# Cross-attention and feed-forward on one core: block moves from three queues instead of two

## The chip, the core and the metric

The kernel runs on one core of a Trainium2 chip. A core has five engines that run their own instruction streams and meet at semaphores: TensorE (PE, with its weight loads as PEld), VectorE (DVE), ScalarE (ACT), GpSimd (POOL) and SyncE (SP). SP, ACT and POOL can also issue DMAs, which move data beside the engines; 16 DMA engines work for the core. The metric is the device time of one execution in microseconds. A program of one core has one span and one granted TensorE clock, here 0.983 of full speed over the span.

## The reference

The inputs are M (512 x 512), x (6250 x 256), a mask (512 x 6250) and the weights. In short:

```python
q = (M @ Wq.T).reshape(e, h, dh).transpose(1, 0, 2)
kv = x @ Wkv.T + bkv
k, v = jnp.split(kv, 2, axis=-1)          # then split by head, 8 heads of 64
sim = jnp.einsum('hid,hjd->hij', q, k) * dh ** (-0.5)
sim = jnp.where(mask, sim, -1000000000.0)
attn = jax.nn.softmax(sim, axis=-1)
out = jnp.einsum('hij,hjd->hid', attn, v)
out = out.transpose(1, 0, 2).reshape(e, h * dh)
out = out @ Wo.T + bo
m = layer_norm(out + M)
ffn = jax.nn.relu(m @ W1.T + b1) @ W2.T + b2
z = layer_norm(ffn + m)
```

512 queries attend to 6250 keys in 8 heads; an output projection, a normalisation, a feed-forward part of width 2048 and a second normalisation follow.

## The kernel before

**Tiling.** The 6250 keys are worked off in 7 chunks of 896 (the last one is padded), the 8 heads in 4 pairs of two, the 512 queries in 4 tiles of 128. So the attention loop has 28 pairs of heads, each with 4 tiles. Matrices are split into a high and a low part, and most products are summed from three matmuls (high by high, low by high, high by low). The softmax is an online one: a running maximum per query, exponentials against it, and a correction factor alpha for what was summed before.

**One pair.** For each tile t PE makes the scores of both heads (step S, L890) in the PSUM tile `slot`; DVE adds the mask and takes the running maximum into `prob` (L734, it writes `negmax`); ACT takes the exponential (step E, L579). The matmul of the probabilities with the values needs the keys on the partitions, so the probabilities must be transposed. DVE transposes 32 x 32 blocks into `st` (step X, L745); what is left is to carry each block row of 32 partitions to another group of 32 partitions. That is done by DMAs, the block moves `pt<-st`: 16 for each half g of `st` (two tiles), from group a of 32 partitions to group b = (a + turn) mod 4, 32 x 896 floats or 112 KB each. A pair has two halves, so 32 block moves; the kernel has 896.

**Who issues them.** In step M SP issues the 12 moves of turns 0, 1 and 2 of a half (L387), in step B ACT the 4 of turn 3 (L631). All 16 raise the same semaphore `landed` of the buffer, and whoever needs the half waits for `PAIR_LANDED`: DVE before it writes that half of `st` again one pair later (step X with even t, L742), and PE before the product with the values two pairs later (step W, L938).

**What else runs beside it.** Step K makes the next pair's keys on PE, H copies them out on ACT (`k_raw`, L602), and L on POOL splits them into `k_hi` and `k_lo` (L486, L489). The next pair's first scores wait for `k_lo` (semaphore `klo_done`, L881). Step Z is the correction of a finished pair: POOL takes `drop` (L461) and keeps `negmax_old`, ACT makes alpha (L635), POOL scales `total` and `acc` with it (L467 to L472). Step J converts the next chunk's x on POOL (L499, L501), in two halves in pair 2 of a chunk. In pair 3 POOL lowers the next chunk's mask (L442). Step F and A add the product of a pair to `acc`. V makes the values on PE, and ACT copies them out (L588). C copies `outT_sb` on ACT (L610).

**What sets the order.** The order is written by hand: the table `ROUNDS` has a line for each pair of a chunk and in it a string for each tile, and every engine walks through the same list of steps and does those that are its own. `FIRST` replaces the first two pairs of the first chunk. `chunk_schedule` turns the words into steps; a step M1 or B1 in the first tile belongs to the pair before. An engine never runs a later step of its own ahead of an earlier one.

Of the kernel before, what the change touches and what calls it, by code (L numbers as in the profile page):

```python
# [41 lines left out]
LANES = P // QUAD  # L42
PAIR_LANDED = 16 * QUAD * QUAD

# [24 lines left out]
)  # L69
# [5 lines left out]
    ('S U2 E0 E1 X M1 R0',  # L75
     'S E0 E1 Z K H L X B1',
     'S U3 E0 E1 U4 X M0 Q',
     'S U5 E0 E1 U6 X B0'),
    ('S U7 V0 E0 V1 E1 X M1',
     'S E0 E1 Z K H L X B1',  # L80
     'S V2 E0 V3 E1 X M0',
     'S E0 V4 E1 X B0'),
)


def chunk_schedule(first, last):

    out = []
    for p in range(PAIRS):
        for t in range(QT):  # L90
            for word in (FIRST if first and p < len(FIRST) else ROUNDS)[p][t].split():
# [6 lines left out]
                elif kind == "X":  # L98
                    step = (kind, p, t - 1) if t else (kind, p - 1, QT - 1)
                elif kind == "V":  # L100
                    step = (kind, 0, i)
                elif kind == "N":
                    if last:
                        continue
                    step = ("V", 1, i)
                elif kind == "U":
                    step = (kind, 0, i)
                elif kind in "WC":
                    step = (kind, p - 2, i)
                elif kind in "FA":  # L110
                    step = (kind, p - 3, i)
                elif kind in "KHL":
                    step = (kind, p + 1, i)
                elif kind in "MB":
                    step = (kind, p - i, i)
                elif kind == "Z":
                    step = (kind, p - 1, i)
# [5 lines left out]
    if last:  # L123
        a, b = PAIRS - 2, PAIRS - 1
        out.extend([("F", 1, 0), ("A", 1, 0), ("N", 1, 0)])
        out.extend([("X", b, 3), ("M", b, 1), ("B", b, 1), ("Z", b, 0), ("I", b, 1), ("O", b, 1)])
        out.extend([("G", 0, 0), ("T", 0, 0), ("D", 0, 0)])
        out.extend([*(("W", a, kt) for kt in range(3)), ("G", 1, 0), ("T", 1, 0), ("D", 1, 0)])
        out.extend([*(("W", a, kt) for kt in range(3, KT)), ("C", a, 0), ("Y", 0, 0), ("F", a, 0), ("A", a, 0), ("N", a, 0)])
        out.extend([("Y", 0, 1), ("Y", 0, 2), ("Y", 0, 3), ("G", a, 0), ("T", a, 0), ("D", a, 0)])  # L130
        out.extend([*(("W", b, kt) for kt in range(KT)), ("C", b, 0), ("Y", 1, 0), ("F", b, 0), ("A", b, 0), ("N", b, 0)])
        out.extend([("Y", 1, 1), ("Y", 1, 2), ("Y", 1, 3), ("G", b, 0), ("T", b, 0), ("D", b, 0)])
        out.extend([("Y", 2, t) for t in range(QT)])
# [3 lines left out]
def build(nc, x, mask, mt, mn, wq, wk, wv, bk, bv, wo, bo, w1, b1, w2, b2, out):  # L137
    with ExitStack() as ctx:
# [100 lines left out]
        xposed = sem("xposed")  # L239
        landed = [sem(f"landed{b}") for b in range(4)]  # L240
        v_filled, v_copied = sem("v_filled"), sem("v_copied")
        f_filled, acc_added = sem("f_filled"), sem("acc_added")
# [110 lines left out]
        def _(sp):  # L353
# [16 lines left out]
            def body(c, sched, parity):  # L370
                for kind, p, i in sched:
                    if kind == "M":
# [10 lines left out]
                        sp.wait_ge(xposed, written)  # L383
                        for turn in (0, 1, 2):
                            for a in (0, 2, 1, 3):
# [45 lines left out]
        def _(pool):  # L431
# [20 lines left out]
            def body(c, sched, parity):  # L452
# [4 lines left out]
                for kind, p, i in sched:  # L457
                    if kind == "Z":
# [11 lines left out]
                        if is_past(n, PAIRS):  # L470
                            pool.wait_ge(acc_added, n - PAIRS + 1)
                        nc.gpsimd.tensor_tensor(by_head(acc[:, own]), by_head(acc[:, own]), per_head(alpha, own), ALU.mult).then_inc(acc_scaled, 1)  # L472
                    if kind == "U" and i % 2 == 1:
                        own = i // 2
# [69 lines left out]
        def _(act):  # L544
# [26 lines left out]
            def body(c, sched, parity):  # L571
                for kind, p, i in sched:
# [42 lines left out]
                    if kind == "B":  # L615
# [12 lines left out]
                        for turn in (3,):  # L628
                            for a in (0, 2, 1, 3):
                                b = (a + turn) % QUAD  # L630
# [52 lines left out]
        def _(dve):  # L683
# [28 lines left out]
            def body(c, sched, parity):  # L712
                final = isinstance(c, int) and c == CHUNKS - 1
                for kind, p, i in sched:
# [24 lines left out]
                    if kind == "X":  # L739
                        g, t2 = i // 2, i % 2  # L740
                        if t2 == 0 and is_past(n, 1):
                            dve.wait_ge(landed[move_buf(p - 1, g)], PAIR_LANDED * moves(c, p - 1))  # L742
                        for h in range(2):
                            dve.wait_ge(exp_done, U * n + 2 * i + h + 1)
# [8 lines left out]
                    if kind == "N":  # L753
# [4 lines left out]
                        nc.vector.tensor_tensor(by_head(acc[:, p]), by_head(acc[:, p]), per_head(inv, p), ALU.mult).then_inc(norm_ready, 1)  # L758
                    if kind == "D":
                        dve.wait_ge(aohi, p + 1)  # L760
# [52 lines left out]
        def _(pe):  # L813
# [58 lines left out]
            def body(c, sched, parity):  # L872
                banks = bank_plan(c, sched)
                for step in sched:
# [56 lines left out]
                    if kind == "W":  # L931
                        if i == 0:
# [4 lines left out]
                            for g in range(2):  # L937
                                pe.wait_ge(landed[move_buf(p, g)], PAIR_LANDED * moves(c, p))  # L938
                        if p == 0:
                            pe.wait_ge(v_copied, KT * c + i + 1)  # L940
# [146 lines left out]
```

## Time and profile before

| | us |
|---|---|
| three runs | 675.67, 677.04, 677.51 |
| median | 677.04 |
| profiled execution, its span from the first to the last instruction | 675.9 |

The profile gives no device time of the profiled execution other than its span; the span lies inside the spread of the three runs.

| engine | busy us | share of the span |
|---|---|---|
| PE | 628.5 | 93% |
| PEld | 393.6 | 58% |
| DVE | 548.6 | 81% |
| ACT | 363.6 | 54% |
| POOL | 255.3 | 38% |

The busy share is a mean over stages that differ: set-up up to about 35 us, the attention loop up to about 550, and the projection and feed-forward behind it. DMA issues do not count as busy time of the engine that issues them; they show as rows of SPq and ACTq. PE's matmuls are pipelined and their ends are modelled, so a row of PE that follows the one before it without a gap is what counts, more than its length. A number in brackets behind a row of a timeline is the idle time of that engine just before it, with the instruction that ended it.

### The profile page before, as it was taken

To read this page: it belongs to the slowest core of one execution; us is meant where nothing else is said; L and a number is where in the kernel's file an instruction comes from. 1 tells how busy PE (TensorE), PEld (TensorE's weight loads), DVE (VectorE), ACT (ScalarE), POOL (GpSimd) and SP (SyncE) were. 2 spreads that over 40 slices of the span, in tenths; PEclk is the share of its full clock that TensorE was granted. 3 is DMA by queue.
4 is the path that set the end of the run, shared out by engine and by line. 5 is a ranking of instruction groups with operands and counts; after the bars stand their busy time and mean duration, and the time that the engine had idled before them with its cause. 6 is when DMAs were issued, how large, how long until landed. Compare 5 with 4: busy or idle time off the path is not lost.

```text
span 675.9 us, 10712 instructions
## 1 busy us (share of the span) xinstructions
PE 628.5 (93%) x3382; PEld 393.6 (58%) x3382; DVE 548.6 (81%) x797; ACT 363.6 (54%) x659; POOL 255.3 (38%) x312
## 2 busy tenths in 40 slices
PE   4999999999999999999999999999998786999996
PEld 3775565545565565655555566555654344688884
DVE  4889999999999999899999999899998826333334
ACT  5576566566665566556665565556564313333332
POOL 3662632264224632164226522363212405422224
PEclk9899999999999999999999999999999798899999
DMA  8079889888898899888997999888787981033221
GB/s 286 11 204 224 219 206 257 215 202 219 232 224 202 214 216 244 209 204 210 238 237 182 221 228 232 207 217 213 197 201 182 264 243 67 32 97 99 90 87 62
DMA packets 56099, 128.30 MB, mean 190 GB/s; under 512 B 15856, under 2 KB 20976, under 8 KB 55792
## 3 DMA queue, kind: packets, MB, share of 16 engines
q1 hardware_dynamic: 45296, 101.97, 59.2%
q10 hardware_dynamic: 10752, 25.70, 14.0%
q8 instruction: 25, 0.41, 0.3%
q14 instruction: 26, 0.21, 0.1%
HBM read 23.80 MB, written 1.05 MB: 37 GB/s over the span
## 4 chain that ended last, share of the span: by engine, by line
PE 55%; DVE 16%; SPq 11%; issue 5%; DMA 4%; ACT 4%; POOL 3%; ACTq 2%; DVEq 0%; POOLq 0%
PE tail L944 14%; PE slot L890 12%; SPq L387 10%; DVE st L745 7%; PE slot L1002 7%; PE slot L997 7%; PE tail L816 6%; PE slot L816 6%; DVE prob L734 4%; DMA pt<-st 2%; ACT prob L579 2%; PE tail L953 2%; ACTq L631 2%; DMA wq_raw<-in_wq 1%; PE slot L848 1%
## 5 line engine op out<-in xcount | busy, mean ns | idle before, releaser
L579 ACT ACTIVATE prob<-prob,negmax 128x896 f32<-128x896 f32 x224 | 233.6, 1043 | 199.0 <-DVE negmax L734 192.0
L734 DVE CUSTOM_DVE_ANT_0 prob<-slot,lower,negmax_old 128x896 f32<-128x896 f32 x224 | 246.2, 1135 | 24.8 <-PE slot L890 24.6
L745 DVE STREAM_TRANSPOSE st<-prob 128x896 f32<-128x896 f32 x224 | 235.3, 1089 | 11.5 <-DMA pt<-st 11.3
L944 PE MATMUL tail<-pt,val 128*64 128x512 f32 x784 | 183.9, 606 | 5.9 <-ACT outT_sb L610 4.7
L944 PEld LDWEIGHTS tail<-pt,val 128*64 128x64 f32 x784 | 51.5, 138 | 100.7 <-issue 93.7
L890 PE MATMUL slot<-k_hi,q_hi 64*128 64x448 f32 x448 | 94.6, 416 | 8.2 <-DVE negmax L734 4.3
L890 PEld LDWEIGHTS slot<-k_hi,q_hi 64*128 64x128 f32 x448 | 42.7, 184 | 75.6 <-issue 67.7
L890 PE MATMUL slot<-k_hi,q_lo 64*128 64x448 f32 x448 | 83.4, 364 | 0.0
L890 PE MATMUL slot<-k_lo,q_hi 64*128 64x448 f32 x448 | 83.1, 363 | 0.0
L467 POOL TENSOR_TENSOR total<-total,alpha 128x8 f32<-128x8 f32 x28 | 5.8, 207 | 186.1 <-ACT alpha L635 186.1
L489 POOL TENSOR_TENSOR k_lo<-k_raw,k_hi 128x896 fp32r<-128x896 f32 x27 | 57.1, 2114 | 3.9 <-POOL k_hi L486 0.2
L442 POOL TENSOR_SCALAR lower<-mask_raw 128x896 bf16<-128x896 uint8 x28 | 27.2, 971 | 49.7 <-DVE negmax L734 39.3
L890 PEld LDWEIGHTS slot<-k_hi,q_lo 64*128 64x128 f32 x448 | 43.3, 185 | 3.1
L890 PEld LDWEIGHTS slot<-k_lo,q_hi 64*128 64x128 f32 x448 | 43.2, 186 | 1.3
L524 POOL TENSOR_TENSOR hid_lo<-hid,hid_hi 128x512 fp32r<-128x512 f32 x15 | 20.6, 1371 | 61.6 <-DVE hid_hi L800 61.6
L816 PE MATMUL tail<-wv_hi,x_hi 128*128 128x512 f32 x98 | 35.7, 445 | 6.7 <-ACT val L588 6.6
L579 ACT ACTIVATION_READ_ACCUMULATOR prob<-prob,negmax 128x1 f32 x224 | 41.8, 187 | 0.0
L816 PE MATMUL slot<-x_hi,wk_hi 128*128 128x448 f32 x112 | 33.4, 380 | 8.2 <-ACT x_hi L554 8.2
L800 DVE CAST hid_hi<-hid 128x512 fp32r<-128x512 f32 x15 | 6.4, 427 | 33.3 <-ACT hid L670 33.3
L816 PE MATMUL slot<-x_lo,wk_hi 128*128 128x448 f32 x112 | 32.2, 369 | 0.0
L816 PE MATMUL slot<-x_hi,wk_lo 128*128 128x448 f32 x112 | 32.1, 368 | 0.0
L461 POOL TENSOR_TENSOR drop<-negmax,negmax_old 128x8 f32<-128x8 f32 x28 | 5.7, 205 | 66.3 <-ACT prob L579 65.8
(127 smaller groups left out, 846.0 us busy)
## 6 DMA issues: line engine op xcount, KB each, us to landing
pt<-st SPq DMA_DIRECT2D x672, 112.0 KB, 3.1
pt<-st ACTq DMA_DIRECT2D x224, 112.0 KB, 3.4
w_raw<-in_w SPq DMA_DIRECT2D x32, 256.0 KB, 2.8
x_raw<-in_x SPq DMA_DIRECT2D x13, 448.0 KB, 4.2
mask_raw<-in_mask SPq DMA_DIRECT2D x7, 448.0 KB, 4.8
mt_raw<-in_mt SPq DMA_DIRECT2D x2, 512.0 KB, 7.2
wo_raw<-in_wo SPq DMA_DIRECT2D x1, 1024.0 KB, 6.6
m_res<-in_mn SPq DMA_DIRECT2D x1, 1024.0 KB, 5.4
```

Source lines behind the costliest of these rows:

```text
L387: sp.dma_start(pt[LANES * b:LANES * b + LANES, buf, a], st[LANES * a:LANES * a + LANES, i, b]).then_inc(landed[buf], 16)
L442: nc.gpsimd.tensor_scalar(lower[:, t], mask_raw[:, t], -1.0, -BIG, ALU.add, ALU.mult).then_inc(lower_ready, 1)
L489: nc.gpsimd.tensor_tensor(kst[1][:, p % 2], k_raw[:], kst[0][:, p % 2], ALU.subtract).then_inc(klo_done, 1)
L524: nc.gpsimd.tensor_tensor(hid_split(i + j, j, 1), hid[:, j], hid_split(i + j, j, 0), ALU.subtract).then_inc(hidlo, 1)
L579: nc.scalar.activation(unit, unit, ACT.Exp, bias=negmax[:, p, u:u + 1], scale=-1.0, accum_out=psumrow[:, p, u:u + 1]).then_inc(exp_done, 1)
L734: nc.vector.tensor_tensor_reduce(out=prob[:, i % 2, h].rearrange("p (b n) -> p b n", b=2), in0=slot[:, j, :, :HALF], in1=lower[:, i].rearr ...
L745: nc.vector.transpose(st[:, g].rearrange("p b (h k) (t i) -> p h k b t i", h=2, t=2)[:, h, :, :, t2], prob[:, i % 2, h].rearrange("p (k b ...
L816: last = nc.tensor.matmul(dst, stationary(a, k), moving(b, k), start=(n == 0), stop=(n == len(terms) - 1))
L890: last = nc.tensor.matmul(slot[:, j, b, :HALF], q2[qa][rows(h), p, P * i:P * i + P], key_half(p, b, kb)[rows(h)], start=(part == 0), stop= ...
L944: last = nc.tensor.matmul(outT[DH * h:DH * h + DH], val[:, val_at(i, parity ^ (p < 0)), head(p, h)], moving, start=(i == 0), stop=(i == KT ...
L997: last = nc.tensor.matmul(slot[:, 2, j], w12[a][:, j, k], mT2[b][:, k], start=(i == 0), stop=(i == len(terms) - 1))
L1002: last = nc.tensor.matmul(slot[:, t // 2, t % 2], hid_split(n, j, a)[:, P * t:P * t + P], w2_split(n, j, b), start=first and i == 0, stop= ...
```

## The change

The block moves are shared out anew. SP keeps turns 0 and 1 (8 moves of a half), ACT keeps turn 3 (4 moves), and turn 2 (4 moves) goes to POOL, in a new step D. D0 stands at the end of the last tile of a pair, behind B0; D1, which belongs to the pair before, stands in the second tile behind Z and K and ahead of H and L. POOL's moves raise a semaphore of their own, `pool_landed`, and both DVE and PE now wait for it beside `landed`. The former DVE step D is renamed AL. ACT and POOL go through the source groups in the order 2, 0, 3, 1, SP in the order 0, 2, 1, 3, so that the queues start in opposite halves of the partitions.

```diff
-PAIR_LANDED = 16 * QUAD * QUAD
+PAIR_LANDED = 16 * QUAD * (QUAD - 1)
+POOL_LANDED = 16 * QUAD
...
     ('S E0 V5 E1 W0 W1 X M1',
-     'S E0 V6 E1 Z K H J0 L X B1',
+     'S E0 V6 E1 Z K D1 H J0 L X B1',
      'S E0 E1 F W2 W3 W4 A X R1 M0',
-     'S E0 E1 W5 W6 C X B0 J1 I'),
+     'S E0 E1 W5 W6 C X B0 D0 J1 I'),
...
+        pool_landed = [sem(f"pool_landed{b}") for b in range(4)]
...
-                        for turn in (0, 1, 2):
+                        for turn in (0, 1):
                             for a in (0, 2, 1, 3):
                                 b = (a + turn) % QUAD
                                 sp.dma_start(pt[LANES * b:LANES * b + LANES, buf, a],
...
+                    if kind == "D":
+                        n, buf = pair_no(c, p), move_buf(p, i)
+                        pool.wait_ge(wv_lo, 1)
+                        if n == 0:
+                            pool.wait_ge(wk_lo, 2)
+                        if n < 2:
+                            pool.wait_ge(q_filled, PAIRS if n else 1)
+                        if n >= 2:
+                            pool.wait_ge(pv_done, KT * (n - 1))
+                        pool.wait_ge(xposed, 2 * (QT * n + 2 * i + 2))
+                        for turn in (2,):
+                            for a in (2, 0, 3, 1):
+                                b = (a + turn) % QUAD
+                                pool.dma_start(pt[LANES * b:LANES * b + LANES, buf, a],
+                                               st[LANES * a:LANES * a + LANES, i, b]).then_inc(pool_landed[buf], 16)
...
                         for turn in (3,):
-                            for a in (0, 2, 1, 3):
+                            for a in (2, 0, 3, 1):
...
                             dve.wait_ge(landed[move_buf(p - 1, g)], PAIR_LANDED * moves(c, p - 1))
+                            dve.wait_ge(pool_landed[move_buf(p - 1, g)], POOL_LANDED * moves(c, p - 1))
...
                                 pe.wait_ge(landed[move_buf(p, g)], PAIR_LANDED * moves(c, p))
+                                pe.wait_ge(pool_landed[move_buf(p, g)], POOL_LANDED * moves(c, p))
```

POOL, in pair 2 of a chunk, from the scaling of `acc` with alpha to the second half of x, before the change:

```order
L472 TENSOR_TENSOR acc<-acc,alpha 128x512 [waits acc_added]
L499 CAST x_hi<-x_raw 128x2x448 [waits filled1,x_in,v_filled,zeroed]
L501 TENSOR_TENSOR x_lo<-x_raw,x_hi 128x2x448 [waits xhi_ready]
L486 CAST k_hi<-k_raw 128x896 [waits drained1,zeroed]
L489 TENSOR_TENSOR k_lo<-k_raw,k_hi 128x896 [waits khi_done,zeroed]
L499 CAST x_hi<-x_raw 128x2x448 [waits x_in,zeroed]
L501 TENSOR_TENSOR x_lo<-x_raw,x_hi 128x2x448 [waits xhi_ready]
```

The first two x rows are J0, the last two J1. The same place of POOL after the change (the line numbers are those of the changed file):

```order
L474 TENSOR_TENSOR acc<-acc,alpha 128x512 [waits acc_added]
L488 DMA pt<-st 32x896 [waits xposed,pv_done,wv_lo_s]
L488 DMA pt<-st 32x896 x3
L516 CAST x_hi<-x_raw 128x2x448 [waits filled1,x_in,v_filled,zeroed]
L518 TENSOR_TENSOR x_lo<-x_raw,x_hi 128x2x448 [waits xhi_ready]
L503 CAST k_hi<-k_raw 128x896 [waits drained1,zeroed]
L506 TENSOR_TENSOR k_lo<-k_raw,k_hi 128x896 [waits khi_done,zeroed]
L488 DMA pt<-st 32x896 [waits xposed,pv_done,wv_lo_s]
L488 DMA pt<-st 32x896 x3
L516 CAST x_hi<-x_raw 128x2x448 [waits x_in,zeroed]
L518 TENSOR_TENSOR x_lo<-x_raw,x_hi 128x2x448 [waits xhi_ready]
```

Four DMA issues (D1) now stand between `acc` and the splits of x and k, and four more (D0) between `k_lo` and the second half of x. In the other pairs D1 stands in the same way between `acc` and `k_hi`.

DVE, at the transpose of a pair's third tile, which is the first to write the second half of `st` again, before the change:

```order
L734 ISA prob,negmax<-slot,lower,negmax_old 128x896 [waits filled2,xposed,zeroed]
L734 ISA negmax 128x1
L745 STREAM_TRANSPOSE st<-prob 128x7x4x32 [waits exp_done,landed1]
L745 STREAM_TRANSPOSE st<-prob 128x7x4x32 [waits exp_done]
L734 ISA prob,negmax<-slot,lower,negmax_old 128x896 [waits stats_kept,lower_ready,filled0,xposed,zeroed]
```

And after it:

```order
L751 ISA prob,negmax<-slot,lower,negmax_old 128x896 [waits filled2,xposed,zeroed]
L751 ISA negmax 128x1
L763 STREAM_TRANSPOSE st<-prob 128x7x4x32 [waits exp_done,pool_landed1,landed1]
L763 STREAM_TRANSPOSE st<-prob 128x7x4x32 [waits exp_done]
L751 ISA prob,negmax<-slot,lower,negmax_old 128x896 [waits stats_kept,lower_ready,filled0,xposed,zeroed]
```

The order of DVE's instructions stays as it was; the transpose waits for one semaphore more.

## Rows read from the trace of the kernel before

**Rows 1.** Stretches: length, busy PE, PEld, DVE, ACT, POOL; clock, DMA share, GB/s.

```profile
330.00:400.00 70.00, 67.59 (x388) 39.29 (x384) 65.56 (x97) 42.68 (x81) 28.34 (x36) 1.00 0.88 223
...
540.00:676.00 136.00, 121.16 (x516) 89.79 (x512) 55.26 (x88) 42.35 (x67) 41.19 (x48) 0.95 0.32 98
```

**Rows 2.** The page's chain that ended last, by engine and by line.

```profile
PE 55%; DVE 16%; SPq 11%; issue 5%; DMA 4%; ACT 4%; POOL 3%; ACTq 2%; DVEq 0%; POOLq 0%
PE tail L944 14%; PE slot L890 12%; SPq L387 10%; DVE st L745 7%; PE slot L1002 7%; PE slot L997 7%; PE tail L816 6%; PE slot L816 6%; DVE prob L734 4%; DMA pt<-st 2%; ACT prob L579 2%; PE tail L953 2%; ACTq L631 2%; DMA wq_raw<-in_wq 1%; PE slot L848 1%
```

**Rows 3.** The list of waits: total us, times, longest.

```profile
POOL total L467 <- ACT alpha L635: 186.1, 22, 9.2
...
DVE st L745 <- DMA pt<-st: 11.3, 18, 2.2
...
PE slot L890 <- DVE negmax L734: 4.3, 7, 2.0
PEld slot L890 <- POOL k_lo L489: 4.2, 5, 0.9
```

**Rows 4.** Timeline of SP's queue, 290 to 400 us: start, length, instruction, count.

```profile
367.07 32.68 SPq L387 DMA_DIRECT2D pt<-st  x48
```

**Rows 5.** Timeline of PE, 329 to 404 us, [idle before, releaser].

```profile
329.26 0.47 PE L890 MATMUL slot<-k_hi,q_hi 64*128 64x448 f32 x2
...
335.37 0.37 PE L890 MATMUL slot<-k_hi,q_lo 64*128 64x448 f32 x2
...
347.42 0.47 PE L890 MATMUL slot<-k_hi,q_hi 64*128 64x448 f32 x2
...
350.00 0.73 PE L816 MATMUL tail<-wv_hi,x_hi 128*128 128x512 f32 x2 [1.10 <-ACT val L588]
...
366.93 0.47 PE L890 MATMUL slot<-k_hi,q_hi 64*128 64x448 f32 x2
...
369.23 3.65 PE L944 MATMUL tail<-pt,val 128*64 128x512 f32 x16 [0.81 <-ACT outT_sb L610]
...
385.00 0.47 PE L890 MATMUL slot<-k_hi,q_hi 64*128 64x448 f32 x2 [0.51 <-DVE negmax L734]
...
403.16 0.48 PE L890 MATMUL slot<-k_hi,q_hi 64*128 64x448 f32 x2
```

**Rows 6.** Timeline of POOL, 326 to 403 us.

```profile
342.72 2.12 POOL L489 TENSOR_TENSOR k_lo<-k_raw,k_hi 128x896 fp32r<-128x896 f32 x1
349.55 0.20 POOL L461 TENSOR_TENSOR drop<-negmax,negmax_old 128x8 f32<-128x8 f32 x1 [4.72 <-ACT prob L579]
...
364.72 2.10 POOL L489 TENSOR_TENSOR k_lo<-k_raw,k_hi 128x896 fp32r<-128x896 f32 x1
...
380.93 2.13 POOL L489 TENSOR_TENSOR k_lo<-k_raw,k_hi 128x896 fp32r<-128x896 f32 x1
...
398.57 2.12 POOL L489 TENSOR_TENSOR k_lo<-k_raw,k_hi 128x896 fp32r<-128x896 f32 x1
```

**Rows 7.** Tile pt: issue times ns min/median/max, starts, forms; landing.

```profile
L387 SPq DMA_DIRECT2D pt<-st x672: 507/593/2057, 35.9 to 549.1; - x168
...
DMA to landing us min/median/max: 2.1/3.2/6.3
```

**Rows 8.** Timeline of DVE, 326 to 403 us.

```profile
336.22 1.11 DVE L734 CUSTOM_DVE_ANT_0 prob<-slot,lower,negmax_old 128x896 f32<-128x896 f32 x1
...
348.22 2.10 DVE L745 STREAM_TRANSPOSE st<-prob 128x896 f32<-128x896 f32 x2
...
352.36 2.10 DVE L745 STREAM_TRANSPOSE st<-prob 128x896 f32<-128x896 f32 x2
```

**Rows 9.** Groups of POOL by line: count, busy us, mean ns, idle before.

```profile
L489 POOL TENSOR_TENSOR k_lo<-k_raw,k_hi 128x896 fp32r<-128x896 f32 x27 | 57.1, 2114 | 3.9 <-POOL k_hi L486 0.2
...
L486 POOL CAST k_hi<-k_raw 128x896 fp32r<-128x896 f32 x27 | 25.2, 935 | 5.3 <-ACT k_raw L602 5.3
...
L465 POOL COPY negmax_old<-negmax 128x8 f32<-128x8 f32 x28 | 5.4, 192 | 3.7
```

More of the change, by code:

```diff
@@ L75 @@
     ('S U2 E0 E1 X M1 R0',
-     'S E0 E1 Z K H L X B1',
[1 row of a table added]
      'S U3 E0 E1 U4 X M0 Q',
-     'S U5 E0 E1 U6 X B0'),
[1 row of a table added]
     ('S U7 V0 E0 V1 E1 X M1',
-     'S E0 E1 Z K H L X B1',
[1 row of a table added]
      'S V2 E0 V3 E1 X M0',
-     'S E0 V4 E1 X B0'),
[1 row of a table added]
 )
@@ L113, in chunk_schedule @@
                     step = (kind, p + 1, i)
-                elif kind in "MB":
+                elif kind in "MBD":
                     step = (kind, p - i, i)
@@ L125, in chunk_schedule @@
         out.extend([("F", 1, 0), ("A", 1, 0), ("N", 1, 0)])
-        out.extend([("X", b, 3), ("M", b, 1), ("B", b, 1), ("Z", b, 0), ("I", b, 1), ("O", b, 1)])
-        out.extend([("G", 0, 0), ("T", 0, 0), ("D", 0, 0)])
-        out.extend([*(("W", a, kt) for kt in range(3)), ("G", 1, 0), ("T", 1, 0), ("D", 1, 0)])
+        out.extend([("X", b, 3), ("M", b, 1), ("B", b, 1), ("D", b, 1), ("Z", b, 0), ("I", b, 1), ("O", b, 1)])
+        out.extend([("G", 0, 0), ("T", 0, 0), ("AL", 0, 0)])
+        out.extend([*(("W", a, kt) for kt in range(3)), ("G", 1, 0), ("T", 1, 0), ("AL", 1, 0)])
         out.extend([*(("W", a, kt) for kt in range(3, KT)), ("C", a, 0), ("Y", 0, 0), ("F", a, 0), ("A", a, 0), ("N", a, 0)])
-        out.extend([("Y", 0, 1), ("Y", 0, 2), ("Y", 0, 3), ("G", a, 0), ("T", a, 0), ("D", a, 0)])
+        out.extend([("Y", 0, 1), ("Y", 0, 2), ("Y", 0, 3), ("G", a, 0), ("T", a, 0), ("AL", a, 0)])
         out.extend([*(("W", b, kt) for kt in range(KT)), ("C", b, 0), ("Y", 1, 0), ("F", b, 0), ("A", b, 0), ("N", b, 0)])
-        out.extend([("Y", 1, 1), ("Y", 1, 2), ("Y", 1, 3), ("G", b, 0), ("T", b, 0), ("D", b, 0)])
+        out.extend([("Y", 1, 1), ("Y", 1, 2), ("Y", 1, 3), ("G", b, 0), ("T", b, 0), ("AL", b, 0)])
         out.extend([("Y", 2, t) for t in range(QT)])
@@ L758, in body @@
                         nc.vector.tensor_tensor(by_head(acc[:, p]), by_head(acc[:, p]), per_head(inv, p), ALU.mult).then_inc(norm_ready, 1)
-                    if kind == "D":
+                    if kind == "AL":
                         dve.wait_ge(aohi, p + 1)
```

16 rows, old and new, of tables (FIRST, ROUNDS) are left out of this document.

## The prediction

> **What bounds the kernel now.** I read the busy time by stretch first [rows 1]. In a stretch of 70 us in the middle of the attention loop PE is busy 67.59 us, DVE 65.56, ACT 42.68 and POOL 28.34, with the DMA engines at 0.88 and the granted clock at 1.00. So PE is back to back to 97%, with 2.41 us idle in 70, and DVE is close behind it. The last 136 us (output projection and feed-forward) have a DMA share of 0.32 and its last block move from SP is issued at 549.1 [rows 7]; the change has nothing to do there.
>
> Then the chain of waits [rows 2]: PE 55%, DVE 16%, and 11% in SP's queue, nearly all of it in L387, the issue of block moves. That looks like an SP bound. The list of waits corrects it [rows 3]: DVE waits 11.3 us in 18 places for a block move to land, but PE, which sets the pace, waits only 4.3 us for DVE's negmax in the whole run, and PE's weight load 4.2 us in 5 places for POOL's k_lo. Most of the lateness that the chain walks through on SP is taken up before it reaches PE. SP itself issues 48 moves in 32.68 us, 0.68 us apart [rows 4]; the 24 of a head pair are 16.3 us of a pair of 18.2 us (347.42 less 329.26 [rows 5]), so it is nearly solid, but what it delays is not what PE waits for.
>
> What I looked at last is POOL, since the change gives it work. POOL has more than half its time free [rows 1], so its sum is no argument. Its order is: k_hi and k_lo of the next pair (L486, L489) stand at the end of a series on POOL, and the next pair's first score matmuls on PE wait for k_lo. Four successive pairs show how much room there is [rows 5, 6]. I call the pairs of a chunk 0 to 3.
> - Pair 1: its scores start at 329.26, the next pair's at 347.42; k_lo ends at 342.72 + 2.12 = 344.84, so 2.58 us of room.
> - Pair 2: from 347.42 to 366.93; k_lo, which stands behind the conversion of x there, ends at 364.72 + 2.10 = 366.82, 0.11 us of room.
> - Pair 3: from 366.93 to 385.00; k_lo ends at 383.06, 1.94 us.
> - Pair 0: from 385.00 to 403.16; k_lo ends at 400.69, 2.47 us.
>
> **The change part by part.** SP loses a third of its moves, 224 of 672. At 0.68 us each a group of 12 shrinks by 2.7 us, and with it the part of the chain on SP. What that is worth to PE is at most what PE now waits for DVE, 4.3 us [rows 3]; DVE's own 11.3 us is the outer bound. ACT's count stays at 224; only the order of its four moves turns, which costs nothing and at best lets two moves run without sharing their source half. The landing now is 3.2 us in the median with a least of 2.1 [rows 7], so this is worth at most 1.1 us of landing, inside the 11.3 us.
>
> DVE waits for one more semaphore at 54 transposes and PE at 56 places. Neither wait ends last where the moves have landed, as they have for PE two pairs ahead; on DVE the cover is the time that it will gain below. I put both at nothing, and the case in which the new semaphore is the late one is a rival.
>
> POOL gains 224 DMA issues, four at D0 and four at D1 in each pair. D0 stands behind k_lo. In pair 1 POOL then sits idle for 4.72 us until the drop of that pair [rows 6], and behind the drop it waits again, up to 9.2 us at a time and 186.1 us in all, for ACT's alpha [rows 3]; this idle time hides D0, and without it D0 would cost the next pair what D1 costs. D1 stands between the acc scaling (L472) and k_hi. What it waits for is done by then (the transposes of pair 1's last tile end at 352.36 + 2.10 = 354.46 [rows 8], and POOL comes to that place in pair 2 two conversions of 3.1 us ahead of 366.82, at about 360; the PV product it needs is that of two pairs before), so it adds no wait, only the time of four issues, which I call x. The whole of x goes in front of k_lo. For D1 nothing hides it but the room above.
>
> Some of the stall comes back: when PE stands at the scores, other things on the way from the scores to alpha catch up. In pair 2 PE waits 1.10 us for a value copy of ACT, in pair 3 0.81 us for outT_sb [rows 5]; both go. In pairs 0 and 1 it is DVE's queue: the second tile's scores end on PE at 335.37 + 0.37 = 335.74 and DVE takes them at 336.22 [rows 5, 8], 0.48 us later. So a pair gets longer by what x has over room plus this: 2.95 us in pair 0, 3.06 in pair 1, 1.21 in pair 2, 2.75 in pair 3.
>
> The count: k_lo runs 27 times [rows 9], the first without a D1 ahead of it. Of the 26 left six are of pair 0, eight like pair 1 (seven, and pair 2 of the last chunk, which converts no x), six of pair 2, six of pair 3.
>
> The price of one issue by POOL is in no row. Below, it could be like POOL's least instruction, 0.192 us (the copy of negmax_old) [rows 9]. The same move costs SP 0.593 us in the median, from 0.507 to 2.057 [rows 7]. Above, a two-input POOL instruction over as many elements per partition as a move has (896) takes 2.114 us, and the one-input k_hi takes 0.935 [rows 9]. A move reads one tensor and POOL has to work it off by program, so k_hi's row is the nearest: I take 0.935, x = 3.74. Then the pairs lose 6 x 0.79 + 8 x 0.68 + 6 x 2.53 + 6 x 0.99 = 4.7 + 5.4 + 15.2 + 5.9 = 31.3 us. The gain on SP's side is nothing in this case, since DVE's lateness no longer is the one that ends last. The profiled execution spans 675.9 us and the median of the runs is 677.04, 1.1 us above; 675.9 + 31.3 + 1.1 = 708.3, predicted 708 us.
>
> The Trainium skill, page DMA: Bandwidth & Descriptors, section Latency and other measured facts, puts the first byte of a DMA from SyncE or ScalarE at about 0.6 us and of one from GpSimd, where a program writes the descriptors, at about 1 us. The first agrees with SP's 0.593 us [rows 7]; by the second x would be 4.0 and the loss 38.1 us, 715 us.
>
> With x at other prices: 0.593 us each gives 2.37 and 7.0 us, 684; 0.7 gives 2.8 and 9.6 us, 687; 1.5 gives 6.0 and 90 us, 767; 2.114 gives 8.46 and 154 us, 831. At 0.192 nothing is lost, and the gain is 4.3 us, 672.7, in the extreme 11.3 us, 665.7.
>
> **The rivals.**
> Faster, the balance pays: POOL's issue is cheap, at most 0.3 us (x up to 1.2, the room of pair 2), and SP's groups of 8 let moves land 2.7 us earlier. For it: SP's queue is solid and 11% of the chain. Against it: PE, busy 97%, waits little for what SP does, and even SP needs 0.507 us at the least [rows 7]. Time 672.7 (4.3 us gained).
> The rule for this case stands in the Trainium skill, page Perfetto Trace Analysis, section DMA Optimizations: where an issuing engine looks solid with descriptor work, spreading the DMAs over SyncE, ScalarE and GpSimd may help. The trace agrees that SP is solid, [rows 4].
>
> A small price, 0.45 to 0.7 us, as on SP: pair 2 alone is late, 3.5 to 9.6 us lost, up to 4.3 gained on the other pairs, so 676 to 687.
>
> A large price, over 1.5 us per issue: D0 then also holds up the second half of x and the lowering of the mask in pair 3; 767 to 831.
>
> The new semaphore is late, on top of the forecast: in pair 1 D1's last issue ends at 344.84 - 3.2 + 3.74 = 345.4 (k_lo's end, less the 3.2 us that k_hi and k_lo take, plus x), and the transpose that refills this half of st starts at 348.22 [rows 8]. With the median landing of 3.2 us that is 348.6, about even; with the longest, 6.3 us, 3.5 us late. From that transpose DVE has 6.2 us of work (348.22 to 354.46) ahead of the second tile's scores of the next pair, while the way over k_lo takes 3.2 + 6.5 us (k_hi and k_lo, then 329.26 to 335.74 on PE). So a landing of up to 3.5 us is free, and each microsecond above costs 26 us in 26 pairs. At 5 us it is 1.5 x 26 = 39 more, 747. For it speaks that the DMA engines are busy for 0.88 of the time [rows 1], against it that SP's and ACT's moves land in 3.2.
>
> **How the numbers follow.** A difference of 0.3% (2 us) is about what a measurement of this kernel can tell from none. Forecast (0.7 to 1.5 us each, 687 to 767): 0.52. Small price: 0.18, of which 0.08 within 0.3% and 0.10 slower. Balance pays: 0.10. Late semaphore: 0.12. Large price: 0.08. So faster 0.10, same 0.08, slower 0.82. The range of 680 to 770 holds the forecast, most of the late semaphore and half of the small price; it leaves out the large price, the gain, and the cheap half of the small price, 2 in 10 or a little more. It is wide because one unknown, the price of an issue, enters 104 times on PE's path.
>
> **What would show it.** Right: four DMA rows of POOL between L472 and the cast to k_hi, each near 0.9 us; PE's wait for POOL's k_lo grown from 4.2 us to some 30; pair 2 longer by about 2.5 us and the others by under 1; SP waiting for DVE and PE between groups instead of issuing without a stop; PE's busy share in the loop under 95%. Wrong: no wait of PE for k_lo (the price is under 0.3 us, or the issue runs beside POOL's arithmetic); DVE's waits on block moves grown over 11.3 us (the late semaphore); or pairs shorter than 18.2 us, which would say that SP's queue was the pace after all.

## The result, and the profile after

The changed kernel takes 707.4 us (median of 4 runs, 702.87 to 708.84) against 677.27 us before: 1.043 times, interval 1.040 to 1.047. The forecast was 708. The time came out as predicted, the way to it did not: two terms of the sum were wrong in opposite directions, and two costs were not in it. That the number met is luck.

The profiled execution after is the quickest of the four, 702.87 us with a span of 701.1, 25.2 us over before's 675.9. Where these 25.2 us lie can be read from the starts of the first scores of each pair and the last `norm` of ACT: the set-up up to pair 1 is 1.2 us shorter, the 26 pairs from there are 17.4 us longer, the last pair and the feed-forward 3.1 us, and what follows the last `norm` 5.9 us. By place in a chunk (sums of the pairs' lengths, score start to score start, in us, each rounded by itself; pair 2 is late in the six chunks in which it converts x):

| pair | count | before | after |
|---|---|---|---|
| 0 | 6 | 109.3 | 110.3 |
| 1 | 7 | 127.4 | 129.1 |
| 2 | 7 | 136.7 | 148.6 |
| 3 | 6 | 106.0 | 108.7 |
| all | 26 | 479.3 | 496.8 |

The stretch of the loop that [rows 1] shows, after (columns as there):

```profile
330.00:400.00 70.00, 65.78 (x380) 39.25 (x380) 63.64 (x94) 41.93 (x79) 42.33 (x62) 1.00 0.82 211
```

PE has lost 1.8 us of its 67.59, DVE 1.9; POOL has gained 14.0 us and is still free for 40% of the time. Its share says nothing about the loss. (The chain of [rows 2] can't be set beside its successor: after, it breaks off at 416 us.) The list of waits, as in [rows 3] (total us, times, longest; the last line is SP's own):

```profile
POOL total L469 <- ACT alpha L652: 166.0, 22, 9.4
PEld slot L908 <- POOL k_lo L506: 24.2, 17, 2.8
PE slot L908 <- POOL k_lo L506: 17.5, 13, 3.5
DVE st L763 <- DMA pt<-st: 6.8, 9, 1.3
DVE st L763 <- issue: 5.6, 5, 3.3
PE slot L908 <- DVE negmax L751: 4.9, 7, 2.0
PE tail L963 <- DMA pt<-st: 3.5, 4, 2.1
SPq L385 <- DVE st L763: 151.0, 43, 15.2
```

PE's weight load waited 4.2 us for k_lo and waits 24.2 now. DVE's waits for landings seem to fall from 11.3 to 6.8 us. But the 5.6 us under `issue`, for which the list finds no releaser, are waits for POOL's moves by the updates of `pool_landed`: together 12.4 us, no less than before. SP, which issued 48 moves without a stop [rows 4], now stands 151 us for DVE's transposes (37.2 before). Its timeline (start, length, instruction, count) has holes, also inside a row, which runs groups of 8 together: the 24 moves of the last row are 0.94 us apart, where it was 0.68.

```profile
339.38 6.20 SPq L389 DMA_DIRECT2D pt<-st  x8
345.68 1.54 SPq L403 DMA_DIRECT2D mask_raw<-in_mask  x1
348.93 22.57 SPq L389 DMA_DIRECT2D pt<-st  x24
```

The pair 2 that answers to [rows 6], on POOL's timeline (start, length, line, operation, count):

```profile
371.56 1.06 POOL L474 TENSOR_TENSOR acc<-acc,alpha 128x512 f32<-128x512 f32 x1
372.57 2.00 POOL L488 DMA_DIRECT2D pt<-st  x4
374.56 0.94 POOL L516 CAST x_hi<-x_raw 128x896 fp32r<-128x896 f32 x1
375.59 2.11 POOL L518 TENSOR_TENSOR x_lo<-x_raw,x_hi 128x896 fp32r<-128x896 f32 x1
377.64 0.93 POOL L503 CAST k_hi<-k_raw 128x896 fp32r<-128x896 f32 x1
378.71 2.09 POOL L506 TENSOR_TENSOR k_lo<-k_raw,k_hi 128x896 fp32r<-128x896 f32 x1
```

The same pair on PE's timeline, from its first scores to those of the next, which answer to the 347.42 and 366.93 of [rows 5]:

```profile
359.45 0.47 PE L908 MATMUL slot<-k_hi,q_hi 64*128 64x448 f32 x2
362.00 0.73 PE L834 MATMUL tail<-wv_hi,x_hi 128*128 128x512 f32 x2 [1.05 <-ACT val L605]
380.86 0.47 PE L908 MATMUL slot<-k_hi,q_hi 64*128 64x448 f32 x2 [1.90 <-POOL k_lo L506]
```

D1's four issues take 2.00 us, k_lo ends at 380.80, the scores start at once behind it, and the pair is 380.86 - 359.45 = 21.41 us long instead of 19.51. The wait of 1.05 us for ACT's copy of val, which the forecast expected to vanish, is still there. The tile pt, as in [rows 7]:

```profile
L389 SPq DMA_DIRECT2D pt<-st x448: 507/594/2319, 34.8 to 566.1; - x150
L648 ACTq DMA_DIRECT2D pt<-st x224: 514/622/2039, 34.8 to 561.9; - x112
L488 POOL DMA_DIRECT2D pt<-st x224: 496/496/736, 36.6 to 561.8; - x112
DMA to landing us min/median/max: 2.1/3.7/9.1
```

POOL's group of issues, to be set beside [rows 9] (k_lo and k_hi are unchanged at 2112 and 942 ns):

```profile
L488 POOL DMA_DIRECT2D pt<-st x224 | 112.0, 505 | 12.7 <-DVE st L763 6.6 <-issue 3.9 <-PE tail L963 1.8
```

POOL spends 0.505 us on an issue, a little less than SP (0.594), not 0.935. The landing is 3.1 us in the median from SP (as before), 4.1 from ACT (3.4 before) and 4.0 from POOL.

Two things stand in no term of the forecast. The first is the clock. Two chunks show the same wait for k_lo at the end of pair 2, 1.9 us, and different things behind it. Stretches of 2 us after (columns as in [rows 1]), around the wait that ends at 150.39 and, last, behind the like wait at 380.86:

```profile
148.00:150.00 2.00, 0.53 (x4) 0.00 (x0) 2.00 (x3) 1.97 (x3) 1.85 (x2) 1.00 0.53 119
150.00:152.00 2.00, 1.61 (x10) 1.47 (x12) 1.08 (x2) 0.71 (x3) 2.00 (x5) 0.71 1.01 296
152.00:154.00 2.00, 2.00 (x8) 0.54 (x8) 1.20 (x3) 0.01 (x1) 1.92 (x3) 0.50 0.94 255
154.00:156.00 2.00, 2.00 (x10) 0.56 (x8) 2.00 (x4) 2.00 (x3) 1.91 (x2) 0.93 0.97 246
...
382.00:384.00 2.00, 2.00 (x12) 0.63 (x10) 1.47 (x3) 0.28 (x1) 1.92 (x4) 1.00 0.99 271
```

The timeline of PE after, at both places:

```profile
150.39 0.47 PE L908 MATMUL slot<-k_hi,q_hi 64*128 64x448 f32 x2 [1.86 <-POOL k_lo L506]
...
152.56 4.48 PE L963 MATMUL tail<-pt,val 128*64 128x512 f32 x16
...
382.29 3.65 PE L963 MATMUL tail<-pt,val 128*64 128x512 f32 x16
```

Behind the wait at 150.39 the granted clock is 0.50, the lower of its two levels (1.2 of 2.4 GHz), and the 16 PV matmuls take 4.48 us; behind the like wait at 380.86 it stays at 1.00 and they take 3.65. The second tile's scores come 6.58 us behind the first and not 5.01, and that pair 3 takes 18.91 us where two undisturbed ones take 17.33. It happens twice in this execution (18.91 and 19.35 us); the three others have a lower mean clock (0.963 to 0.973 against 0.978) and spans 3.4 to 5.9 us longer. No trace shows where in them the clock was low.

The second is the end of the program. The drain of POOL's sequencer in the kernel before (count, duration least, median and most in ns, first and last start in us):

```profile
L138 POOLq DRAIN  x1: 399/399/399, 672.3 to 672.3; - x1
```

and after:

```profile
L139 POOLq DRAIN  x1: 9232/9232/9232, 691.6 to 691.6; - x1
```

It starts behind POOL's last `shift` and ends at 700.9. The output had landed at 695.0: the program's last wait, 5.8 us on SP's side (0.2 before), is not for it.

### The profile page after: what moved, and what is told of

It is laid out like the page before. It is cut to its first block and busy times, and to the rows that moved or that the text cites. A ratio compares the mean times of both kernels' runs of the same rounds, so it can differ in the third digit from the quotient of the medians.

```text
span 701.1 us, 10798 instructions
## 1 busy us (share of the span) xinstructions
PE 631.1 (90%) x3382; PEld 394.2 (56%) x3382; DVE 551.8 (79%) x797; ACT 363.6 (52%) x659; POOL 365.6 (52%) x536
## 3 DMA queue, kind: packets, MB, share of 16 engines
HBM read 23.80 MB, written 1.05 MB: 35 GB/s over the span
## 5 line engine op out<-in xcount | busy, mean ns | idle before, releaser
L751 DVE CUSTOM_DVE_ANT_0 prob<-slot,lower,negmax_old 128x896 f32<-128x896 f32 x224 | 246.5, 1137 | 40.1 <-PE slot L908 37.2
L963 PE MATMUL tail<-pt,val 128*64 128x512 f32 x784 | 186.2, 612 | 4.3 <-DMA pt<-st 3.5
L488 POOL DMA_DIRECT2D pt<-st x224 | 112.0, 505 | 12.7 <-DVE st L763 6.6
L506 POOL TENSOR_TENSOR k_lo<-k_raw,k_hi 128x896 fp32r<-128x896 f32 x27 | 57.0, 2112 | 4.3 <-POOL k_hi L503 0.9
```

The costliest lines, as they stand in the source:

```text
L488: pool.dma_start(pt[LANES * b:LANES * b + LANES, buf, a], st[LANES * a:LANES * a + LANES, i, b]).then_inc(pool_landed[buf], 16)
L506: nc.gpsimd.tensor_tensor(kst[1][:, p % 2], k_raw[:], kst[0][:, p % 2], ALU.subtract).then_inc(klo_done, 1)
L751: nc.vector.tensor_tensor_reduce(out=prob[:, i % 2, h].rearrange("p (b n) -> p b n", b=2), in0=slot[:, j, :, :HALF], in1=lower[:, i].rearr ...
L963: last = nc.tensor.matmul(outT[DH * h:DH * h + DH], val[:, val_at(i, parity ^ (p < 0)), head(p, h)], moving, start=(i == 0), stop=(i == KT ...
```

## The experiments

**Is it the order on POOL or the transfers?** Four kernels part the two. The first moves D1 into POOL's wait for alpha:

```
-     'S E0 V1 E1 Z K D1 H L X B1',
+     'S E0 V1 E1 D1 Z K H L X B1',
...
-     'S E0 E1 Z F K D1 H L A X B1',
+     'S E0 E1 D1 Z F K H L A X B1',
```

> The kernel after, with POOL's step D1 moved ahead of step Z (the drop and the wait for alpha), where POOL stands idle 6 to 9 us in a pair; every move, queue and semaphore stays. Theory 1 (order): the pairs grew because D1's four issues, 2.0 us, stand between alpha and k_hi, k_lo. Then the k_lo waits fall back to those of before (1.6 us on PE, 4.2 us on the weight load), the pairs lose their 17 us, and what is left is the longer end of the program (about 5.8 us) and up to 3 us in the last pair: 683 to 687. Theory 2 (transfers): the pairs grew because the moves on POOL's queue land later (4.0 us against 3.1 on SP's): the order changes nothing, 700 to 709.

Measured: 693.57 us (1.022, interval 1.019 to 1.026), between the two theories. Of the 18.2 us that its profiled run spans beyond before's, 6.5 lie in the pairs, 5.2 in the last pair, 5.9 behind the last `norm` and 0.6 in the set-up. Pair 2 is back at 19.5 to 19.7 us in five of six chunks (138.3 us for the seven), so the order was its whole loss. But pair 3 is no better (109.2), and a pair 3 on POOL's timeline shows why the new place isn't free there:

```profile
383.08 1.99 POOL L488 DMA_DIRECT2D pt<-st  x4
385.09 0.22 POOL L463 TENSOR_TENSOR drop<-negmax,negmax_old 128x8 f32<-128x8 f32 x1
385.44 0.19 POOL L467 COPY negmax_old<-negmax 128x8 f32<-128x8 f32 x1
385.63 0.20 POOL L469 TENSOR_TENSOR total<-total,alpha 128x8 f32<-128x8 f32 x1
```

In pairs 0 to 2 POOL waits up to 9 us between drop and total; in pair 3 alpha follows the drop at once, so whatever stands ahead of the drop delays k_lo by its full length (it ends 18.13 us behind the start of a pair 3, 16.12 before). The sum of POOL's waits for alpha (186.1 us in 22 places [rows 3]) hides that six of the 28 pairs have none.

The second puts POOL time, and no transfer, at D1's place in the kernel before:

```
...
+ if kind == "H" and pair_no(c, p) > 0:
+     for turn in range(5):
+         pool.wait_ge(spun, 5 * (pair_no(c, p) - 1) + turn)
+         nc.gpsimd.memset(idle[:], 0.0).then_inc(spun, 1)
```

> The kernel before, with five small memsets of a spare tile on POOL in front of k_hi of every pair but the first, chained so that they take about 1.9 us together; no move leaves SP. Theory 1 (order): these 1.9 us cost in the pairs what D1 cost, 15 to 18 us, and the end stays short: 692 to 696. Theory 2 (transfers): they cost nearly nothing, at most the 4.7 us that the forecast's own room and recovery give for 2.0 us: 677 to 682.

Measured: 682.91 us (1.007, interval 1.005 to 1.009). Its waits for k_lo (total us, times, longest) grow as they did after:

```profile
PEld slot L896 <- POOL k_lo L495: 15.0, 11, 2.4
PE slot L896 <- POOL k_lo L495: 10.4, 7, 3.0
```

The memsets delay k_lo by 1.48 us and not by 1.9 (it ends 20.88 us behind the start of pair 2, 19.40 before). Pair 2 grows by 1.42, the delay less the room of 0.11, and now the next pair gives back 0.9 (16.84 us against 17.72 in the second chunk). So a stall is made up, in part, in the pair that follows it, not in the one that ends with it: the wait for val lies 2.5 us behind the start of pair 2 (362.00 against 359.45 above), and PE was on time there. Net, 4.8 us are lost in the pairs and 0.2 behind them. Neither theory had this size; the second comes closer. With ten memsets instead of five:

> The kernel before, with ten of the chained memsets in front of k_hi instead of five; the five delayed k_lo by 1.48 us, so ten delay it by about 2.95. Theory F (the forecast's room and recovery: free up to 2.95, 3.06, 1.21 and 2.75 us in pairs 0 to 3): 6 x 1.74 + 6 x 0.20 = 11.6 us, 689. Theory 1 (no recovery in pair 2, whose own start is not late; pair 3 regains 0.9 us and is then bound by its own k_lo; rooms 2.47, 2.58, 0.11 and 1.94): pairs 0 and 1 lose 6, pair 2 loses 17, pair 3 some 3, and the granted clock falls behind some of the pauses, 2 to 6 us more: 703 to 709.

Measured: 712.04 us (1.050, interval 1.046 to 1.054), 34 us lost, above both; theory 1 has the right kind and is short by 3 to 9 us. The forecast's rooms with its recovery, which give 11.6, are refuted. The missing part is for the most part the clock again. Its list of waits has

```profile
PE slot L896 <- POOL k_lo L495: 30.9, 20, 3.5
```

and the stretches behind one of these waits (columns as in [rows 1]) are

```profile
393.00:395.00 2.00, 1.73 (x14) 1.12 (x14) 0.00 (x0) 0.00 (x0) 0.22 (x1) 0.82 1.04 305
395.00:397.00 2.00, 2.00 (x8) 0.75 (x8) 1.77 (x3) 0.58 (x1) 1.64 (x2) 0.50 1.05 273
```

Here PE stood 2.89 us, the clock falls to 0.50 behind the pause, and pair 3 is 19.9 to 20.1 us long in five chunks of six instead of giving time back; the one without a fall takes 18.3. Two pairs 0 have a fall too (20.0 and 20.1 us against 18.4). By these differences, an estimate, the seven falls cost some 12 us, where theory 1 had put 2 to 6. A pause of PE costs more than its length when the clock falls behind it.

The third leaves only D0 on POOL:

```
-     'S E0 V1 E1 Z K D1 H L X B1',
+     'S E0 V1 E1 Z K H L X B1',
...
- for turn in (0, 1):
+ for turn in ((0, 1, 2) if i else (0, 1)):
```

> The kernel after, with POOL issuing only the four moves of D0; those of D1 stay on SP, which then issues 8 moves in one half and 12 in the other. Theory 1 (order): D0 stands in POOL's idle time, so the pairs cost nothing, and the longer end (5.8 us) with up to 3 us in the last pair is left: 683 to 687. Theory 2 (transfers): half of the 17 us in the pairs stays beside the end: 691 to 694.

Measured: 690.83 us (1.021, interval 1.018 to 1.023). The pairs sum to 481.0 us, 1.6 over before, and PE's weight load waits 4.1 us for k_lo, as before. Three kernels described below, in which POOL issues no transfer, one or four, sum to 480.5 to 481.2 us, so a cost of D0 in the pairs is not shown. 13.7 us are lost all the same: in the profiled run, the quickest, 6.2 of 11.8 at the end (drain 9.56 us) and 2.9 in the last pair. There D0 stands ahead of step O, so that POOL's split of wo is late (539.07 is 22.0 us behind the last pair's first scores, 16.5 before) and now lies beside a product of DVE. POOL's timeline in this run (start, length):

```profile
539.07 4.52 POOL L531 TENSOR_TENSOR wo_lo<-wo_raw,wo_hi 128x2048 fp32r<-128x2048 f32 x1
```

and DVE's:

```profile
541.25 2.89 DVE L777 TENSOR_TENSOR acc<-acc,inv 128x512 f32<-128x512 f32 x1
```

The product takes 0.69 us wherever POOL is not at it, and here ends half a microsecond behind wo_lo; in the profile after the overlap is shorter and it takes 1.33. The Trainium skill, page SBUF — State Buffer, section SBUF: two separate sides, says that a VectorE operation with two SBUF inputs and a GpSimd operation that reads SBUF lock each other out of a shared pair of ports, the later one for the whole of the earlier: the trace agrees, with 2.89 us against 0.69.

To see whether that is the last pair's loss, only this D0 was moved in the kernel after:

```
-     'S E0 E1 N0 X B0 D0 O'),
+     'S E0 E1 N0 X B0 O D0'),
```

> The kernel after, with only the last D0 of the program moved behind step O. Theory 1: in the last pair O is no longer late, so that wo_lo no longer lies beside DVE's product of acc and inv (0.69 us alone, 2.9 us beside it in the run with D0 only) and drop and alpha come earlier: 2 to 3.5 us less than after, 704 to 705. Rival: the last pair is late for the landings, not for O: no change, 707.

Measured: 705.56 us (1.040, interval 1.037 to 1.043); the interval meets that of after, so no gain is shown. The collision is gone (the product is back at 0.69 us), but the last `norm` of the profiled run comes 162.67 us behind the last pair's first scores, as after (162.11; 159.05 before). The traces show why. ACT takes the program's last alpha straight behind its own four issues of the last half (start, length, count); before:

```profile
541.84 2.69 ACTq L631 DMA_DIRECT2D pt<-st  x4
544.57 0.21 ACT L635 ACTIVATE alpha<-drop 128x8 f32<-128x8 f32 x1 [9.44 <-PE tail L944]
```

and after:

```profile
559.82 3.47 ACTq L648 DMA_DIRECT2D pt<-st  x4
563.33 0.21 ACT L652 ACTIVATE alpha<-drop 128x8 f32<-128x8 f32 x1 [11.96 <-POOL drop L463]
```

From the last pair's first scores alpha starts at 30.17 us before and at 32.68 after; the drop that the second row names had ended 0.8 us earlier, ACT's last issue just before. Of the 2.5 us, 1.1 is the landing for which DVE's transpose waits there (POOL's moves land 1.0 us behind those of SP and ACT), 0.6 the collision, and 0.8 the issues themselves: the last of the four takes 1.40 us instead of 0.61. In all four traces in which POOL issues its last D1 beside them it takes 1.40 to 1.56, in nine others 0.61 to 0.64; by what POOL's issue holds up ACT's, no run tells. With O ahead of D0 alpha comes at 31.89, 0.8 earlier, and 1.3 us are lost again right behind it, where the granted clock is 0.50 from 568.0 on and the first products with wo take 0.63 us each instead of 0.39.

**All three places at once.** D1 goes ahead of Z in pairs 0 to 2, the D1 of pair 3's round back to SP, the last D0 behind O; 196 moves stay on POOL.

```
-     'S E0 E1 Z F K D1 H L A X B1',
+     'S E0 E1 Z F K H L A X B1',
...
+ for turn in ((0, 1, 2) if i and p == PAIRS - 2 else (0, 1)):
```

> The kernel after with three places changed: D1 ahead of step Z in the rounds of pairs 0, 1 and 2, where POOL waits for alpha; the D1 that fell into the round of pair 3, where POOL has no such wait, back on SP; and the last D0 of the program behind step O (the split of wo). POOL still issues 192 or more of its 224 moves. Theory 1 (three places on POOL and the drain): k_lo is as early as before, the last pair loses its 2 to 3 us, and only the drain at the end (5.8 us) and a stray pause of PE are left: 682 to 685. Theory 2 (a third queue makes the moves themselves land later): the pairs keep at least 5 us of loss and the last pair 2: 690 to 695.

Measured: 684.81 us (1.012, interval 1.008 to 1.015), within theory 1. Pair 2 sums to 135.9 us (before 136.7), the weight load's waits for k_lo are as before (4.1 us in 5 places), the last `norm` is 0.7 us late, and the program's last wait takes 3.8 us. The pairs together keep 3.1 us over before, 1.3 to 2.0 over the three kernels named above. So of the 30 us some 20 lay in the places where the issues stood (22.6 us are gone, 2 of them by a shorter drain, 6.95 us), and some 3 at most in a third queue as such. A sign of it: SP's moves land in 3.9 us (3.1 before), and PE's waits for DVE's negmax sum to 8.3 us (4.3 before, up to 5.5 in the three kernels).

**What the drain at the end depends on.** One load of 2 KB by POOL at the start of the program (`pool.dma_start(bv_sb[:], bv)`), and four moves only:

> The kernel before, with the load of bv (2 KB) issued by POOL at the start of the program with its own semaphore, instead of by SP; it is the only transfer on POOL's queue. Theory A (fixed end): as soon as POOL has issued any transfer, its drain at the end of the program takes 9.2 us instead of 0.4, and the end is 5.8 us later: 682 to 684. Theory B (by count): the drain grows with the number of transfers (224 gave 9.2 us, so one gives 0.04 us more): 677.

> The kernel before, with only the four moves of the first pair's D0 issued by POOL, the other 220 stay on SP. For the drain of POOL at the end, which took 0.40 us in before, 0.49 after one load from memory, 9.6 after 112 moves and 9.2 after 224. Theory A (it comes with any such move inside SBUF): 9.2 us or more, and the time 5 to 6 us over before, 682 to 684. Theory B (it grows with the transfers up to a limit): under 1 us with four moves (0.4 + 4 x 0.09 by the one load), 677.

Measured: 678.17 us (1.002, interval 1.000 to 1.004) with a drain of 0.49 us, and 678.90 (1.001, interval 0.999 to 1.003) with 0.74: no fixed price, theory B in both. Then 120 and 132 moves (`D1_ON_POOL = (5, 9)` and `(5, 9, 13, 17, 21)`: the pairs whose D1 is POOL's beside all D0, all in the harmless places):

> POOL issues D0 of every pair and D1 of two pairs, 120 moves in all (the other 776 on SP and ACT); the two D1 stand ahead of step Z, the last D0 behind step O. For POOL's drain at the end, which took 0.40 us with no move, 0.74 with 4, 9.56 with 112, 6.95 with 196 and 9.23 with 224. Theory A (the drain is 0.40 us and about 0.082 us for each move since a count that starts anew after every 116: 112, 80 and 108 moves then give 9.6, 7.0 and 9.3): 4 moves past 116, so 0.73 us, the end is not late, and the time is 678 to 681. Theory B (it grows to a ceiling of 7 to 9.6 us and stays there): 7 us or more, 682 to 685.

> As the kernel with 120 moves on POOL, but with D1 of five pairs instead of two there: 132 moves. The drain took 0.40 us with none, 0.74 with 4, 9.56 with 112, 10.21 with 120 (0.082 us a move), but 6.95 with 196 and 9.23 with 224, as if 116 moves no longer counted. Theory A (they fall off between 120 and 132): 0.40 + 16 x 0.082 = 1.7 us, the end is no longer late, and the time is 681 to 683. Theory B (they fall off later, or it is another thing than the count): 0.40 + 132 x 0.082 = 11.2 us, 688 to 691.

Measured: 688.46 us (1.016, interval 1.012 to 1.020) with 120, 680.81 (1.005, interval 1.003 to 1.008) with 132. The drain with 120:

```profile
L138 POOLq DRAIN  x1: 10211/10211/10211, 675.4 to 675.4; - x1
```

and with 132:

```profile
L138 POOLq DRAIN  x1: 2371/2371/2371, 677.1 to 677.1; - x1
```

With 120 moves both theories missed: nothing had fallen off, no ceiling of 9.6 us held, and 0.40 + 120 x 0.082 gives the 10.2 us. With 132 most has fallen off, as theory A of that run says, though to 2.37 us and not to 1.7. Twelve moves more make the kernel 7.7 us quicker. So POOL's drain costs 0.082 us for each of its moves up to 120, and somewhere up to 132 most of the count is dropped; 196 moves leave 6.95 us and 224 leave 9.23. By what rule the count is dropped, two runs on either side don't tell.

**The other two parts of the change.** ACT's order alone (`for a in (2, 0, 3, 1)` in the kernel before):

> The kernel before, with only ACT's order of sources changed to that of after (2, 0, 3, 1), so that SP and ACT begin in opposite halves. Theory 1 (what the forecast said): nothing, within 0.3% of before, 676 to 679. Rival: the queues then meet in the same engines or rows, ACT's moves land later (3.4 us before, 4.1 us in after), and a part of the loss is here: 680 or more.

Measured: 677.57 us (1.000, interval 0.998 to 1.001): nothing, as forecast. And SP's relief without POOL:

```
# SP, step M
- for turn in (0, 1, 2):
+ for turn in (0, 1):
...
# ACT, step B
- for turn in (3,):
+ for turn in (2, 3):
```

> The kernel before, with ACT issuing two of the four turns (8 moves of a half) and SP two; nothing on POOL. This is the relief of SP by itself, from the other side: Theory 1 (what the forecast said): SP's list is worth at most the 4.3 us of its rows, and ACT's four more issues (2.6 us a half) stand ahead of its exps, so no gain: 677 to 684. Rival (the relief is worth having if POOL is not used): 674 or less.

Measured: 703.29 us (1.036, interval 1.032 to 1.040), no gain, and a far larger loss than theory 1 gave. SP's moves do land earlier (2.8 us against 3.1). But in the list of waits (total us, times, longest)

```profile
ACT prob L579 <- issue: 155.0, 42, 4.7
DVE st L745 <- DMA pt<-st: 25.0, 24, 2.6
PE slot L890 <- DVE negmax L734: 11.6, 10, 2.9
```

ACT's exps stand 155 us behind its own issues (4.8 before). The Trainium skill, page DMA: Bandwidth & Descriptors, section Issuing engines are not separate DMA queues, says that issuing from several engines saves only the issuing time on a sequencer: the trace agrees, since the time saved on SP, whose moves PE hardly waits for, is spent on ACT ahead of its exps (155 us of waits) and on POOL ahead of k_lo (24.2 us).

No version was quicker than the kernel before; the best that takes a real part of SP's list to POOL (132 moves) is 0.5% slower.

## Why the prediction came out, step by step

- PE sets the pace and SP's list is worth little: held. SP lost a third of its moves and waits 151 us, and the time rose; without POOL the relief lost 26 us. DVE waits 12.4 us for landings, 11.3 before.
- ACT's order costs nothing: held (1.000).
- D0 is hidden: held in the pairs (1.6 us in 26 pairs, inside the spread of kernels without it), not in the last one, where it pushes step O beside DVE's product. "The change has nothing to do there", said of the last 136 us, was wrong: 3.1 us in the last pair and 5.9 us at the end.
- D1 stands in front of k_lo, and pair 2 pays most: held, 12.0 of the pairs' 17.4 us.
- The price of an issue, "I take 0.935, x = 3.74": mis-sized. It measured 0.505 us, x = 2.0. k_hi's row was the nearest in form (it reads as many elements per partition); SP's issue of the same move, 0.593, was the nearer one. (The forecast's loss for 0.7 us adds up to 9.8, not 9.6; the 687 stays.) The figure of the Trainium skill (page DMA: Bandwidth & Descriptors, section Latency and other measured facts) that the forecast set beside it, about 1 us to the first byte, is not what the issue takes of POOL: that is 0.505 us, and the landing came 0.9 us later than SP's. Nor is SP's 0.593 us, which the forecast set beside the Trainium skill's 0.6, a first byte: it is the length of an issue.
- The recovery, "Some of the stall comes back": mis-sized. In pair 2 the 1.10 us did not come back in the pair that stalls; the next one returned 0.9 at most (five memsets) and 0.1 to 0.8 after, where that pair 3's own k_lo, 17.27 us behind its start, sets its end.
- With x = 2.0 the forecast's own sum is 6 x 0.79 = 4.7 us. That is its rival of a small price, 676 to 687, whose price came true and whose time did not. The profiled run adds what the sum lacked: recovery that did not come in pair 2 (12.0 us instead of 4.7), of which the pairs 3 gave back about 1; the fall of the clock behind the pauses (3.6 us, two pairs 3 against 17.33); 2.8 us in pairs 0 and 1, which the forecast held free at this price; the last pair and the end (9.0); less 1.2 in the set-up. The other three executions take 3.4 to 5.9 us more at a lower mean clock, and that this is more of the same falls is argued, not shown. An issue taken 1.9 times too dear stood in for all of this.
- The late semaphore, "I put both at nothing": small, not nothing. Of the 54 transposes that wait for it, POOL's moves landed last in seven, by 0.1 to 1.0 us, 4.7 us in all. The 1.0 us in the program's last pair lies on the way to the last alpha; five of the others lie in pairs 0, and what they cost PE is not shown. The rival's 39 us are not seen. PE waits 3.5 us for landings.

What stays open is the 2.8 us of pairs 0 and 1, how much of the 1.6 to 3.1 us that the pairs keep with well-placed issues is more than the spread between runs, why ACT's last issue is longer beside POOL's, and the rule by which the drain's count drops.

## What to carry to other kernels

Before giving an in-order engine new work, look for the wait in which it stands idle in every repetition, not in the sum: here the pairs lost 17 us with the four issues in front of k_lo, 7 with them ahead of the wait for alpha, and 3 once the pair without that wait was left out. A pause of PE can cost more than its length, when the granted clock falls behind it, or less, when it does not: behind the two waits of 1.9 us above, the next pair was 1.2 us longer than before in the one case and 0.8 shorter in the other. And read the end of the program and the last repetition by themselves: work that is hidden in the loop can come due there.

## What the runs showed of the hardware

- POOL's issue of a move of 32 x 896 words holds POOL for 0.496 to 0.736 us; on SP's queue the same issue takes 0.594 in the median.
- POOL's drain at the end takes 0.40 us without transfers of its own, 0.49 after one load, 0.74 after 4 moves, 9.56 after 112, 10.21 after 120, 2.37 after 132, 6.95 after 196, 9.23 after 224.
- Behind a pause of PE of 1.86 us the granted clock fell to 0.50, and behind one of 1.90 us it stayed at 1.00.
- DVE's product of two tiles (0.69 us) took 2.89 us beside a POOL subtraction.
- The last of ACT's four issues of a half took 1.40 to 1.56 us in the four traces in which POOL issued moves beside it at the end of the loop, 0.61 to 0.64 in nine others.
